# A second expert stage whose scatters add into the output in DRAM, one at a time

## The chip, the cores and the metric

One core of a Trainium2 chip runs the whole program. The metric is the device time of one execution in microseconds. All tensors here are float32.

## The reference

The input x is 4 sequences of 512 tokens of 128 features. Four layers follow each other, each with a layer normalization ahead of it and its result added to x: a gated recurrence, a layer of experts in which each token goes to one of 8 experts, cross-attention with 8 heads against 512 keys, and a second layer of experts. The change lies in the last one:

```python
probs = softmax(x @ router_w.T); token_probs, idx = top_k(probs, 2)
# for every expert e, on the tokens that chose it, with gate g:
y = gelu(x @ wg.T + bg) * (x @ w1.T + b1)      # 512 hidden
acc = acc + (y @ w2.T + b2) * g                # 128 features
out = x + acc
```

So each of the 2048 tokens gets two results, from two different experts, and the output is x plus both.

## The kernel before, in words

Tokens live in X, a tensor of 128 partitions x 16 x 128 in SBUF. While attention runs, each token's normalized row is written twice to a table in DRAM (`slots`), once for each of its two experts, sorted by expert (line 1442). Each row of that table carries the 128 features, the number of the row to which the result belongs (`DEST`) and the gate. For unused places `DEST` is 1e6. `DEST` is written on line 1679: the token's number for the first choice, the token's number plus 2048 for the second.

The function `experts` then works through the table in tiles of 128 rows, each of one expert. There are NT = 39 tiles in the second expert stage, some of which can be empty. Per tile:

- SP loads the tile's rows into `xs` (8 buffers, line 1145) and the expert's weights into `WG` and `W1` (4 buffers each, lines 1149 and 1152). From tile 8 on it first waits until the scatter of the tile eight before has landed (`s_sc`, line 1142).
- TensorE turns the rows (line 1175), multiplies with WG and W1 (line 1180, eight matmul instructions each) and with w2 (line 1211). Its queue is written in the order first half of tile i+1, turn of tile i+2, second half of tile i+1, result of tile i.
- ScalarE does the gelu (line 1243), VectorE the product (line 1272), and then the result `y` (4 buffers): bias (line 1284) and gate (line 1287). Before it overwrites a `y` it waits for the scatter four tiles before (line 1282).
- GpSimd turns `DEST` of tile i+2 into an integer (`take`, line 1310), waits for `y` of tile i (`s_yg`, line 1317), and scatters its 128 rows to the table `byrow` in DRAM by one indirect DMA (line 1319). An index beyond the bounds check is dropped.

As a token's two results go to different rows of `byrow` (2 x 2048 rows), scatters need no order among themselves, and several may be under way.

At the end SP waits for all scatters (line 1155) and reads `byrow` back in four parts (line 1159), VectorE adds both results of each part to X (line 1300), and SP copies each part of X to the output (line 1162). The output in DRAM has the same form as X, so row p * 16 + j of it, seen as 2048 rows, is token row (p, j), the same number as `DEST` of the first choice.

The first expert stage uses the same function with `out` None: 23 tiles, one choice, plain scatters that attention reads back.

Of the kernel before, what the change touches and what calls it, by code (L numbers as in the profile page):

```python
# [22 lines left out]
ALU = mybir.AluOpType  # L23
# [3 lines left out]
P = 128  # L27
SEQS, CHUNKS = 4, 4
TILES = SEQS * CHUNKS
D = 128  # L30
# [20 lines left out]
XS_N = 8  # L51
# [6 lines left out]
def slot_tiles(choices):  # L58
    return choices * TILES + E - 1
# [1021 lines left out]
def experts(nc, sems, chain, bank, layer, X, C, weights, expert_i, slots, byrow, s_w, w_count, out, s_out, start_i=None):  # L1081

    w1, w2, b1, b2, wg, bg = weights
    K = layer + 1
    NT = slot_tiles(K)
# [3 lines left out]
    s_xs, s_ew, s_sc = sems.xs, sems.ew, sems.sc  # L1089
    s_xt, s_xT, s_ha, s_hb, s_ra, s_rb, s_y, s_yb, s_yg, s_take, s_bk = (  # L1090
        sems.xt, sems.xT, sems.ha, sems.hb, sems.ra, sems.rb, sems.y, sems.yb, sems.yg, sems.take, sems.bk)
# [3 lines left out]
    def rounds(n, k):  # L1095

        return len(range(k, T0, n))

    with ExitStack() as ctx:
        def sb(name, shape, dt=F32):  # L1100
            return ctx.enter_context(nc.sbuf_tensor(f"e{layer}_{name}", shape, dt))
# [6 lines left out]
        hT = [sb(f"hT{i}", [P, F]) for i in range(2)]  # L1108
        y = [sb(f"y{i}", [P, D]) for i in range(4)]
        dst = sb("dst", [P, NT], I32)  # L1110
        back = sb("back", [P, CHUNKS, K, 4, D]) if out is not None else None
        block = ctx.enter_context(nc.Block())

        BX, BA, BB, BY = bank[0], bank[1:3], bank[3:5], bank[5:7]
# [2 lines left out]
        def picks(eng, table, name, most, batch, ahead):  # L1117

            found = []

            def pick(i):
                while i >= len(found):
                    lo = len(found)
                    regs = [eng.alloc_register(f"{name}{layer}_{lo + j}") for j in range(min(batch, NT - lo))]
                    eng.load(regs, table[0:1, lo:lo + len(regs)])  # L1125
                    found.extend(nc.snap(r).with_bounds(min_val=0, max_val=most) for r in regs)  # L1126
                return found[i]

            pick(ahead)
            return pick  # L1130

        def col(t, e, k):
            return t[:, bass.ds(e * FT + k, 1)]

        @block.sync
        def _(sp):
            start = picks(sp, start_i, "start", slots.shape[0] - P, PICKS, 0) if start_i is not None else None
            e = picks(sp, expert_i, "expert", E - 1, PICKS, 0)
            for i in range(NT):
                if i >= XS_N:  # L1140

                    sp.wait_ge(s_sc[i % 4], 16 * (rounds(4, i % 4) + (i - XS_N) // 4 + 1))
                    sp.wait_ge(s_yg, T0 + i - XS_N + 1)
                src = slots[i * P:(i + 1) * P, :] if start_i is None else slots[bass.ds(start(i), P), :]
                sp.dma_start(xs[i % XS_N][:, :], src).then_inc(s_xs[i % XS_N], 16)  # L1145
                if gated:
                    if i >= W_N:
                        sp.wait_ge(s_ha, T0 + i - W_N + 1)
                    sp.dma_start(WG[i % W_N][:, :], wg[:, bass.ds(e(i) * F, F)]).then_inc(s_ew[i % W_N], 16)  # L1149
                if i >= W_N:  # L1150
                    sp.wait_ge(s_hb, T0 + i - W_N + 1)
                sp.dma_start(W1[i % W_N][:, :], w1[:, bass.ds(e(i) * F, F)]).then_inc(s_ew[i % W_N], 16)

            for k in range(4):
                sp.wait_ge(s_sc[k], 16 * (rounds(4, k) + len(range(k, NT, 4))))
            if out is not None:
                by_token = byrow.rearrange("(c p j) d -> p c j d", c=K, p=P)
                for g in range(CHUNKS):
                    sp.dma_start(back[:, g, :, :, :], by_token[:, :, 4 * g:4 * g + 4, :]).then_inc(s_xs[g], 16)  # L1159
                for g in range(CHUNKS):  # L1160
                    sp.wait_ge(s_bk, g + 1)
                    sp.dma_start(out[:, 4 * g:4 * g + 4, :], X[:, 4 * g:4 * g + 4, :]).then_inc(s_out, 16)
                sp.wait_ge(s_out, 16 * CHUNKS)

        def landed(eng, i):
            eng.wait_ge(s_xs[i % XS_N], 16 * (rounds(XS_N, i % XS_N) + i // XS_N + 1))
# [93 lines left out]
        @block.vector  # L1260
        def _(dve):
            def rest(i):

                if i >= NT:
                    return
                dve.wait_ge(s_hb, T0 + i + 1)
                if i >= 2:
                    dve.wait_ge(s_y, T0 + i - 1)
                if gated:
                    dve.wait_ge(s_ra, T0 + i + 1)  # L1270
                    for t in range(FT):
                        last = dve.scalar_tensor_tensor(hT[i % 2][:, t * P:(t + 1) * P], BB[i % 2][:, t * P:(t + 1) * P], col(b1, e(i), t),  # L1272
                                                        hg[i % 2][:, t * P:(t + 1) * P], ALU.add, ALU.mult)
                else:
                    for t in range(HALF, FT):
                        last = dve.tensor_scalar(hT[i % 2][:, t * P:(t + 1) * P], BB[i % 2][:, (t - HALF) * P:(t - HALF + 1) * P],
                                                 col(b1, e(i), t), 0.0, ALU.add, ALU.max)
                last.then_inc(s_rb, 1)

            def result(i):  # L1280
                if i >= 4:
                    dve.wait_ge(s_sc[i % 4], 16 * (rounds(4, i % 4) + i // 4))
                dve.wait_ge(s_y, T0 + i + 1)
                dve.tensor_tensor(y[i % 4][:, :], BY[i % 2][:, 0:D], b2[:, bass.ds(e(i) * D, D)], ALU.add).then_inc(s_yb, 1)
                landed(dve, i)
                dve.wait_ge(s_yb, T0 + i + 1)
                dve.tensor_scalar(y[i % 4][:, :], y[i % 4][:, :], xs[i % XS_N][:, GATE:GATE + 1], None, ALU.mult).then_inc(s_yg, 1)  # L1287

            e = picks(dve, expert_i, "expert", E - 1, 20, NT - 1)
            dve.wait_ge(s_w, w_count)  # L1290
            rest(0)
            for i in range(NT):
                rest(i + 1)
                result(i)
            for g in range(CHUNKS if out is not None else 0):

                dve.wait_ge(s_xs[g], 16 * (rounds(XS_N, g) + len(range(g, NT, XS_N)) + 1))
                xg = X[:, 4 * g:4 * g + 4, :]
                for c in range(K):
                    chain.run(dve, dve.tensor_tensor(xg, xg, back[:, g, c, :, :], ALU.add))  # L1300
                dve.sem_inc(s_bk, 1)

        @block.gpsimd
        def _(pool):

            def take(i):

                if i < NT:
                    landed(pool, i)
                    pool.tensor_copy(dst[:, i:i + 1], xs[i % XS_N][:, DEST:DEST + 1]).then_inc(s_take, 1)  # L1310

            take(0)
            take(1)
            for i in range(NT):
                take(i + 2)
                pool.wait_ge(s_take, T0 + i + 1)
                pool.wait_ge(s_yg, T0 + i + 1)

                pool.indirect_dma_start(out=byrow, out_offset=bass.IndirectOffsetOnAxis(  # L1319
                    ap=dst[:, i:i + 1].bitcast(U32), axis=0), in_=y[i % 4][:, :], in_offset=None,  # L1320
                    bounds_check=K * TILES * P - 1, oob_is_err=False).then_inc(s_sc[i % 4], 16)


def attention(nc, top, chain, bank, a, X, C, V, Kq, VW, wr, norm, byrow, plan_i, cum, expert_i, start_i, slots, ffn_loads, s_ffn1):
# [3 lines left out]
    def sem(name):  # L1328
        return top.enter_context(nc.semaphore(f"t_{name}"))

    with ExitStack() as ctx:
        def sb(name, shape, dt=F32):
# [4 lines left out]
        back = sb("back", [P, CHUNKS, 4, D])  # L1337
# [23 lines left out]
        rows = [[sb(f"rows{c}{h}", [P, ROW]) for h in range(2)] for c in range(2)]  # L1361
# [6 lines left out]
        s_rx, s_rt, s_rxT, s_rl, s_rs, s_rex, s_rone, s_rr, s_plan, s_dup, s_free, s_sc, s_link, s_cum = (  # L1368
            sem(n) for n in ("rx", "rt", "rxT", "rl", "rs", "rex", "rone", "rr", "plan", "dup", "free", "sc", "link", "cum"))
# [15 lines left out]
        NT = slot_tiles(2)  # L1385
# [24 lines left out]
        with nc.Block() as block:  # L1410
# [181 lines left out]
            def _(dve):  # L1592
# [78 lines left out]
                def normalize(r, rows):  # L1671
                    for h in range(2):
                        xj = X[:, at(r * 2 + h), :].rearrange("p a n -> p (a n)")
                        last = dve.tensor_scalar(rows[0][h][:, 0:D], xj, mv2[:, h, 0:1], rs2[:, h:h + 1], ALU.subtract, ALU.mult)
                    last.then_inc(s_rx, 1)

                    for c in range(2):
                        for h in range(2):
                            last = dve.tensor_scalar(rows[c][h][:, DEST:DEST + 1], V[:, at(r * 2 + (V_ROW + h))],
                                                     float(c * TILES * P), None, ALU.add)  # L1680
                    link(r, last)

                def shift(r):
# [167 lines left out]
```

## Time and profile before

| | us |
|---|---|
| time, median of 3 runs | 722.04 (720.91 to 724.85) |
| the profiled execution | 723.63, its span 721.8 |
| TensorE busy | 613.2 (85% of the span) |
| VectorE busy | 434.3 (60%) |
| ScalarE busy | 318.4 (44%) |
| GpSimd busy | 179.1 (25%) |
| the 62 scatters of line 1319 on GpSimd | 60.5 busy, 976 ns each |

The span is what the profile covers, from the first instruction to the last event; the time of an execution is a little longer. The second expert stage stands in the last fifth of the span, from 586 us on. An indirect DMA appears twice in a profile: as busy time of GpSimd, which writes its descriptors, and as time to landing, which is counted from the start of that instruction until its semaphore says that all bytes are written.

### The profile page before, as it was taken

What the parts mean: (1) busy time and instruction counts of PE and PEld (TensorE: products, weight loads), DVE (VectorE), ACT (ScalarE), POOL (GpSimd) and SP (SyncE); (2) the same over time, 40 slices, a digit from 0 to 9 for tenths busy, and PEclk for the clock granted to TensorE, in tenths of its full rate; (3) what the DMA queues carried; (4) which work ended last, traced back from release to release, by engine and by line L of the source; (5) the groups of instructions that cost most, each with busy time, mean ns of one, the idle gap of its engine ahead of it and who ended that gap; (6) DMA issues with size and microseconds to landing.
All of it is one profiled execution on the core that took longest, in us unless ns stands there. A gap on an engine that the chain in (4) does not pass through costs nothing. (4 is left out here: it accounts for less than half of the span.)

```text
span 721.8 us, 15976 instructions
## 1 busy us (share of the span) xinstructions
PE 613.2 (85%) x4984; PEld 510.8 (71%) x4984; DVE 434.3 (60%) x1563; ACT 318.4 (44%) x849; POOL 179.1 (25%) x249
## 2 busy tenths in 40 slices
PE   3957799899399568999999999999999229999990
PEld 2546798855299536777777777777777129999990
DVE  6589644564056358766666666666666605555553
ACT  1653353136233225655555555555555014545440
POOL 0056681005346400000102020202020313343431
PEclk9979899979789869999999999999999559999995
DMA  7179209550266270000000000000000047585835
GB/s 231 31 140 199 46 5 171 93 147 30 77 181 194 82 185 1 1 1 6 11 0 15 0 15 0 15 0 15 0 15 0 23 133 246 176 283 179 285 113 174
DMA packets 67305, 63.45 MB, mean 88 GB/s; under 512 B 18285, under 2 KB 49010, under 8 KB 66993
## 3 DMA queue, kind: packets, MB, share of 16 engines
q1 hardware_dynamic: 63728, 56.39, 30.2%
q0 software_dynamic: 3520, 6.35, 2.6%
q8 instruction: 30, 0.49, 0.3%
q14 instruction: 27, 0.21, 0.1%
HBM read 43.75 MB, written 19.89 MB: 88 GB/s over the span
## 5 line engine op out<-in xcount | busy, mean ns | idle before, releaser
L1503 PEld LDWEIGHTS bank<-wide,t_PT 128*128 128x128 f32 x1024 | 131.6, 191 | 54.8 <-issue 47.7
L1503 PE MATMUL bank<-wide,t_PT 128*128 128x128 f32 x1024 | 136.8, 277 | 3.1 <-DVE X L1734 2.7
L1465 PE MATMUL bank<-wide,t_xq 128*128 128x512 f32 x260 | 135.4, 604 | 0.8 <-POOL t_xq L1430 0.8
L1576 ACT ACTIVATE t_PT<-bank 128x512 f32<-128x512 f32 x128 | 76.4, 597 | 126.2 <-PE bank L1518 126.2
L1595 DVE TENSOR_REDUCE t_nmx<-bank 128x1 f32<-128x512 f32 x130 | 89.6, 689 | 54.1 <-PE bank L1465 50.0
L1550 ACT ACTIVATE t_Pr<-bank,t_nmx 128x512 f32<-128x512 f32 x129 | 88.0, 682 | 4.7 <-DVE t_nmx L1595 4.7
L1319 POOL DMA_INDIRECT byrow<-e_y,e_dst x62 | 60.5, 976 | 89.9 <-DVE e_y L1287 73.9
L1272 DVE SCALAR_TENSOR_TENSOR e_hT<-bank,c,e_hg 128x128 f32<-128x128 f32 x156 | 44.1, 344 | 59.3 <-ACT e_hg L1243 57.8
L1518 PE MATMUL bank<-C,t_Pr 128*128 128x128 f32 x512 | 77.4, 274 | 0.0
L1180 PE MATMUL bank<-e_xT,e_W 128*128 128x128 f32 x496 | 70.7, 283 | 1.3 <-DMA e_W<-in_w1a 1.3
L1442 POOL DMA_INDIRECT slots<-t_rows,plan_i x28 | 27.3, 973 | 169.5 <-DVE plan_i L1722 163.1
L1232 ACT ACTIVATE e_xT<-bank 128x128 f32<-128x128 f32 x62 | 17.2, 278 | 116.0 <-PE bank L1175 116.0
L1180 PEld LDWEIGHTS bank<-e_xT,e_W 128*128 128x128 f32 x496 | 64.6, 199 | 1.7 <-ACT e_xT L1232 1.6
L1734 DVE SCALAR_TENSOR_TENSOR X<-bank,t_rec,X 128x128 f32 (+1 forms) x128 | 44.9, 351 | 29.9 <-DVE t_rec L1729 23.3
L1518 PEld LDWEIGHTS bank<-C,t_Pr 128*128 128x128 f32 x512 | 60.4, 142 | 2.7 <-ACT t_Pr L1550 2.7
L1243 ACT ACTIVATE e_hg<-bank,cg 128x128 f32<-128x128 f32 x156 | 44.5, 372 | 1.7 <-PE bank L1180 1.5
L1180 PE MATMUL bank<-e_xT,e_WG 128*128 128x128 f32 x312 | 43.0, 282 | 2.0 <-DMA e_W<-in_w1b 2.0
L1211 PE MATMUL bank<-u,e_hT 128*128 x312 | 41.4, 276 | 1.1 <-DVE e_hT L1272 1.0
L1465 PEld LDWEIGHTS bank<-wide,t_xq 128*128 128x128 f32 x260 | 40.1, 194 | 2.3 <-POOL t_xq L1430 1.2
L1180 PEld LDWEIGHTS bank<-e_xT,e_WG 128*128 128x128 f32 x312 | 39.5, 199 | 2.4 <-issue 2.4
L1175 PE MATMUL bank<-C,e_xs 128*128 128x128 f32 x62 | 17.7, 285 | 26.2 <-DMA e_xs<-slots 26.2
L1211 PEld LDWEIGHTS bank<-u,e_hT 128*128 128x128 f32 x312 | 38.0, 192 | 1.5 <-issue 1.5
(277 smaller groups left out, 910.7 us busy)
## 6 DMA issues: line engine op xcount, KB each, us to landing
slots<-fill SPq DMA_DIRECT2D x10, 1040.0 KB, 15.8
e_WG<-in_wgb SPq DMA_DIRECT2D x39, 256.0 KB, 3.3
e_W<-in_w1b SPq DMA_DIRECT2D x39, 256.0 KB, 3.8
e_W<-in_w1a SPq DMA_DIRECT2D x23, 256.0 KB, 3.1
e_xs<-slots SPq DMA_DIRECT2D x62, 65.0 KB, 3.2
w2a<-in_w2a SPq DMA_DIRECT2D x1, 2048.0 KB, 7.5
u<-in_w2b SPq DMA_DIRECT2D x1, 2048.0 KB, 9.7
e_back<-byrow SPq DMA_DIRECT2D x4, 512.0 KB
```

The costliest lines, as they stand in the source:

```text
L1180: last = pe.matmul(dst[:, (t - lo) * P:(t - lo + 1) * P], w[i % W_N][:, t * P:(t + 1) * P], xT[i % 2][:, :], start=True, stop=True)
L1211: last = pe.matmul(BY[i % 2][:, 0:D], hT[i % 2][:, t * P:(t + 1) * P], w2[:, bass.ds(e(i) * F + t * D, D)], start=(t == 0), stop=(t == FT ...
L1243: last = act.activation(hg[i % 2][:, t * P:(t + 1) * P], BA[i % 2][:, t * P:(t + 1) * P], ACT.Gelu, bias=col(bg, e(i), t))
L1272: last = dve.scalar_tensor_tensor(hT[i % 2][:, t * P:(t + 1) * P], BB[i % 2][:, t * P:(t + 1) * P], col(b1, e(i), t), hg[i % 2][:, t * P:( ...
L1319: pool.indirect_dma_start(out=byrow, out_offset=bass.IndirectOffsetOnAxis(ap=dst[:, i:i + 1].bitcast(U32), axis=0), in_=y[i % 4][:, :], in ...
L1465: pe.matmul(BS[u % 4][:, :], xq[u // HEADS][:, :], Kq[:, hd, :], start=True, stop=True).then_inc(s_s, 1)
L1503: last = pe.matmul(BO[:, 0:D], PT[u % 2][:, t * P:(t + 1) * P], VW[:, u % HEADS, t, :], start=(t == 0), stop=(t == KT_N - 1))
L1518: last = pe.transpose(BT[u % 2][:, t * P:(t + 1) * P], Pr[u % 2][:, t * P:(t + 1) * P], ident)
L1550: act.activation(Pr[u % 2][:, :], BS[u % 4][:, :], ACT.Exp, bias=nmx[:, u:u + 1], accum_out=den[:, u:u + 1]).then_inc(s_e, 1)
L1576: act.activation(PT[u % 2][:, :], BT[u % 2][:, :], ACT.Copy).then_inc(s_pt, 1)
L1595: dve.tensor_reduce(nmx[:, u:u + 1], BS[u % 4][:, :], AX.X, ALU.max, negate=True).then_inc(s_m, 1)
L1734: dve.scalar_tensor_tensor(xj, BO[:, 0:D], rec[:, u:u + 1], xj, ALU.mult, ALU.add).then_inc(s_acc, 1)
```

## The change

The output in DRAM takes the part of `byrow` in the second expert stage. SP copies all of X to the output once, ahead of the loads of tile 2. Each scatter then adds its rows to the output's rows in DRAM (`compute_op` add). As a token's two results now go to the same row, each scatter waits until the one before has landed, and the first one until the copy of X has. The read-back, VectorE's additions and the four last copies are gone. The second choice's `DEST` is now the same number as the first's. In the first expert stage nothing changes.

```diff
@@ sync
             for i in range(NT):
+                if i == 2 and out is not None:
+                    sp.dma_start(out[:, :, :], X[:, :, :]).then_inc(s_out, 16)
                 if i >= XS_N:
...
             for k in range(4):
                 sp.wait_ge(s_sc[k], 16 * (rounds(4, k) + len(range(k, NT, 4))))
-            if out is not None:
-                by_token = byrow.rearrange("(c p j) d -> p c j d", c=K, p=P)
-                for g in range(CHUNKS):
-                    sp.dma_start(back[:, g, :, :, :], by_token[:, :, 4 * g:4 * g + 4, :]).then_inc(s_xs[g], 16)
-                for g in range(CHUNKS):
-                    sp.wait_ge(s_bk, g + 1)
-                    sp.dma_start(out[:, 4 * g:4 * g + 4, :], X[:, 4 * g:4 * g + 4, :]).then_inc(s_out, 16)
-                sp.wait_ge(s_out, 16 * CHUNKS)
@@ vector
                 result(i)
-            for g in range(CHUNKS if out is not None else 0):
-                dve.wait_ge(s_xs[g], 16 * (rounds(XS_N, g) + len(range(g, NT, XS_N)) + 1))
-                xg = X[:, 4 * g:4 * g + 4, :]
-                for c in range(K):
-                    chain.run(dve, dve.tensor_tensor(xg, xg, back[:, g, c, :, :], ALU.add))
-                dve.sem_inc(s_bk, 1)
@@ gpsimd
+            rows = byrow if out is None else out.rearrange("p j d -> (p j) d")
             take(0)
             take(1)
             for i in range(NT):
                 take(i + 2)
                 pool.wait_ge(s_take, T0 + i + 1)
                 pool.wait_ge(s_yg, T0 + i + 1)
-                pool.indirect_dma_start(out=byrow, out_offset=bass.IndirectOffsetOnAxis(
+                if out is not None:
+                    if i:
+                        pool.wait_ge(s_sc[(i - 1) % 4], 16 * (rounds(4, (i - 1) % 4) + (i - 1) // 4 + 1))
+                    else:
+                        pool.wait_ge(s_out, 16)
+                pool.indirect_dma_start(out=rows, out_offset=bass.IndirectOffsetOnAxis(
                     ap=dst[:, i:i + 1].bitcast(U32), axis=0), in_=y[i % 4][:, :], in_offset=None,
-                    bounds_check=K * TILES * P - 1, oob_is_err=False).then_inc(s_sc[i % 4], 16)
+                    bounds_check=TILES * P - 1, oob_is_err=False,
+                    compute_op=ALU.bypass if out is None else ALU.add).then_inc(s_sc[i % 4], 16)
@@ attention, line 1679
-                                                     float(c * TILES * P), None, ALU.add)
+                                                     0.0, None, ALU.add)
```

## Rows read from the trace of the kernel before

**Rows 1.** Windows: us, busy us (instructions) per engine, clock, DMA share, GB/s.
```profile
0.00:30.00 30.00, 17.67 (x64) 10.88 (x65) 15.87 (x74) 10.88 (x28) 0.51 (x6) 0.94 0.53 157
30.00:60.00 30.00, 19.49 (x76) 13.23 (x75) 26.49 (x43) 14.57 (x35) 11.62 (x8) 0.77 0.70 121
...
588.00:600.00 12.00, 9.51 (x58) 9.09 (x59) 2.74 (x10) 4.71 (x14) 0.56 (x3) 0.67 0.93 294
...
597.39:702.96 105.57, 104.55 (x932) 104.20 (x933) 61.01 (x227) 48.95 (x186) 43.21 (x73) 1.00 0.68 212
```

**Rows 2.** Timeline of GpSimd: start, us, line and instruction, idle before and its releaser.
```profile
609.27 0.97 POOL L1319 DMA_INDIRECT byrow<-e_y,e_dst  x1 [1.61 <-DVE e_y L1287]
...
612.06 0.97 POOL L1319 DMA_INDIRECT byrow<-e_y,e_dst  x1 [1.62 <-DVE e_y L1287]
```

**Rows 3.** Chain of waits, from 704.5 us to the end: start, us, what.
```profile
704.73 0.55 DVE e_y L1287
...
706.10 2.08 DMA byrow<-e_y,e_dst
...
708.32 0.38 SPq L1159
...
708.76 5.79 DMA e_back<-byrow
...
714.57 0.70 DVE X L1300
...
718.43 0.69 DVE X L1300
```

**Rows 4.** Timeline of all engines at the stage's start.
```profile
586.39 0.36 SPq L1145 DMA_DIRECT2D e_xs<-slots  x1
...
588.31 0.19 POOL L1310 CAST e_dst<-e_xs 128x1 int32<-128x1 f32 x1 [9.13 <-DMA e_xs<-slots]
...
589.46 0.33 SPq L1145 DMA_DIRECT2D e_xs<-slots  x1
...
590.83 2.05 PE L1180 MATMUL bank<-e_xT,e_WG 128*128 128x128 f32 x8 [1.99 <-DMA e_W<-in_w1b]
...
592.88 1.91 PE L1180 MATMUL bank<-e_xT,e_W 128*128 128x128 f32 x8
...
593.66 0.18 POOL L1310 CAST e_dst<-e_xs 128x1 int32<-128x1 f32 x1 [2.31 <-DMA e_xs<-slots]
...
594.59 1.69 PE L1180 MATMUL bank<-e_xT,e_WG 128*128 128x128 f32 x8
...
596.11 0.27 PE L1175 MATMUL bank<-C,e_xs 128*128 128x128 f32 x1
...
600.53 1.00 POOL L1319 DMA_INDIRECT byrow<-e_y,e_dst  x1 [6.69 <-DVE e_y L1287]
```

**Rows 5.** Line 1442, attention's scatters of rows, 290 to 560 us.
```profile
L1442 POOL DMA_INDIRECT slots<-t_rows,plan_i x24: 957/959/1011, 341.1 to 528.1; - x24
...
DMA to landing us min/median/max: 2.3/2.3/2.6
```

**Rows 6.** Tile e_y, 575 to 722 us: the landings of its scatters.
```profile
DMA to landing us min/median/max: 2.2/3.6/5.7
```

**Rows 7.** DMA queues, 698 to 703.9 us (40 slices, then q0), and 703.9 to 709.
```profile
DMA  1000000000000000910000000000000000090000
...
q0 software_dynamic: 82, 0.11, 6.6%
...
q0 software_dynamic: 64, 0.00, 0.9%
```

**Rows 8.** Line 1319, 698.5 to 699.4 us: one scatter and its landing.
```profile
L1319 POOL DMA_INDIRECT byrow<-e_y,e_dst x1: 974/974/974, 698.8 to 698.8; - x1
...
DMA to landing us min/median/max: 2.2/2.2/2.2
```

More of the change, by code:

```diff
@@ L1110, in experts @@
         dst = sb("dst", [P, NT], I32)
-        back = sb("back", [P, CHUNKS, K, 4, D]) if out is not None else None
         block = ctx.enter_context(nc.Block())
```

## The prediction

> **What bounds the kernel now.** I read the windows of the second expert stage first, then the chain of waits of the last 17 us, then the landings of the transfers that the change touches.
>
> The stage is 39 tiles of 128 rows. From 597.39 to 702.96 us TensorE is busy 104.55 of 105.57 us at a granted clock of 1.00, while the DMA engines are busy 0.68 of the time [rows 1]. The reader sees an engine without gaps: TensorE sets the pace. The pace itself stands in GpSimd's timeline, where two scatters in a row start at 609.27 and 612.06: 2.79 us per tile [rows 2]. The scatters are hidden: they run beside TensorE, and several can be under way at once, since only the buffer `y[i % 4]` and the slot ring `xs` wait for them.
>
> The end is different. In the chain of waits the last scatter starts at 706.10 and lands 2.08 us later, at 708.18. Then the read-back takes from 708.76 for 5.79 us, eight additions of 0.70 us each run on VectorE to 719.12, and the last copy to the output ends the span at 721.8 [rows 3]. From 708.18 to 721.8 is 13.6 us of pure tail.
>
> **The change, part by part.**
>
> Removed: the four read-backs, the eight additions and the four last copies, so the whole 13.6 us tail. Nothing else hides there and nothing becomes late in their place but the scatters themselves. If the scatters kept their pace, the span would end at 708.2 plus the 0.14 us that SP needs to see the landing (708.18 to 708.32 [rows 3]).
>
> Kept at no cost: `DEST` gets 0.0 instead of 2048 added for the second choice, the same instruction count. The smaller bounds check is one immediate value. The bytes written per scatter are the same.
>
> Added, first: a copy of X to the output, 1.05 MB, put into SP's queue ahead of the loads of tile 2. From 588 to 600 us the DMA engines are already 0.93 busy at 294 GB/s [rows 1], so what is queued behind the copy comes 1.05 MB / 294 GB/s = 3.6 us later: rows and weights of tile 2 and all after them. The rows of tile 2 are issued at 589.46 and are there by 593.66, when GpSimd reads their index; TensorE turns them at 596.11 [rows 4]. With 3.6 us more they are there at 597.3, 1.2 us late, and that turn stands in TensorE's queue ahead of tile 0's result, so the first scatter moves from 600.53 [rows 4] by about 1.2 us. Bounds: 0 (the copy shares the engines instead of going first) and 3.6 us. The first scatter's wait for this copy itself costs nothing: issued at about 589.5, it is done well before 600.
>
> Added, second, and this decides: each scatter waits until the one before has landed. The wait stands in GpSimd's queue right ahead of the scatter; behind it stand the next tile's index copy (`take`) and the next scatter. The index copy for tile i+2 is issued before the wait of scatter i, so it is never the late one. VectorE waits for a free `y` four tiles behind, SP for the landing eight tiles behind, TensorE through VectorE: all of these slow down together to the pace of the chain of scatters, if that is slower than 2.79 us.
>
> One link of that chain is the landing time L plus the time from the landing to the next start. The second part can be read at the last scatter: VectorE's multiplication ends at 704.73 + 0.55 = 705.28, the scatter starts at 706.10, so 0.82 us go by between a satisfied wait and the start [rows 3]; in the steady stretch the same step is always there, hidden. GpSimd's descriptor work, 0.96 us in the nearest rows [rows 5], lies inside L, as landing is counted from the start.
>
> L is the unknown. No row of this trace has a scatter that adds. The nearest rows are plain scatters: the 24 scatters of rows that attention issues from 341 to 528 us, on idle DMA engines, took 2.3 us median and 2.6 at most [rows 5]; this stage's own 39, beside the weight loads, took 2.2 / 3.6 / 5.7 us (least, median, most) [rows 6]. Lower bound for L: 2.3, an addition that costs nothing on engines that feel no load. Upper bound: the loaded median with a whole read of 128 rows from DRAM put in series, for which the first load of rows stands, 586.39 to 588.31 or 1.9 us on idle engines [rows 4]: 3.6 + 1.9 = 5.5. Below 2.3 nothing speaks: the chain would have to land sooner than the same bytes without the addition. I take the middle, 3.9. It agrees with a count by parts: the load thins out when the tiles come at 4.7 instead of 2.79 us (the same 0.64 MB per tile), which gives back perhaps half of the 1.3 us between 2.3 and 3.6, and the read of the old rows adds around 0.9.
>
> The Trainium skill ("Collectives: The Full Stack", the section on why ReduceScatter is half of AllGather) says that an addition in the DMA engines costs no arithmetic, only a second read of the same size on the same ring. This case's trace can't confirm it; what it shows is how short the data phase of a scatter is (below), and by that rule L would stay near 3.0. It is the first rival below.
>
> Not every tile carries rows. In the last 5 us two scatters moved 64 packets and 0.00 MB; the two before them 0.11 MB [rows 7]. So 2 of 39 are empty and would take the 2.08 us of the last one; 37 take L.
>
> The sum, for the span: first start 600.5 + 1.2 = 601.7; 38 gaps of 0.82 = 31.2; two empty landings 4.2; end 0.1; together 637.2, plus 37 L. With L = 3.9 this is 637.2 + 144.3 = 781.5 us. The profiled execution took 723.63 us for a span of 721.8, so 1.8 us lie around it, and its time is 1.6 us above the median of the three runs, 722.04; I keep it as the base. Forecast: 783.3 us, against 723.6. Read as a difference: -13.6 for the tail, and about 37 x (0.82 + 3.9 - 2.79) = +71 for the chain, +1.2 for the copy, and about +1 for the empty ones.
>
> The point from which it turns: 637.2 + 37 L = 721.8 gives L = 2.29 us, just the landing of a plain scatter on idle engines. So everything that the addition or the load costs beyond the idle case is loss, 37 times.
>
> **The rivals.**
>
> First: the addition is nearly free. In the stretch with two scatters and no loads, each shows its data only in one or two slices of 0.15 us [rows 7]; a second pass of that adds 0.15 to 0.3 us to the idle 2.3, and the thinner load adds 0.4 instead of 1.3. L = 3.0, span 748.2, time 750 us. For it: the short data phase. Against it: the old rows have to come from DRAM before anything can be written, and a read's answer is missing in that count. 0.22.
>
> Second: the addition is dear: read and write of each row in series on every engine, or the descriptor work of GpSimd, one more source per row, grows from 0.97 us by a good part. L = 5.5, span 637.2 + 203.5 = 840.7, time 842 us. For it: nothing in the trace bounds it; against it: the weight loads leave the engines free more than half of the time then. 0.13.
>
> Third: TensorE's clock falls because it now waits in each tile. At 1.2 GHz the three groups of eight matmuls took 2.05, 1.91 and 1.69 us, with the turn 0.2: 5.9 us per tile [rows 4], above the 4.7 of the chain, so TensorE would set the pace: 708.2 + 38 x (5.9 - 2.79) + 1.2 + 0.1 = 827.7, time 829 us. Against it: where TensorE was busy 0.59 and 0.65 of a stretch (0:30 and 30:60), the granted clock was still 0.94 and 0.77 [rows 1], and at 0.77 a tile needs 2.79 / 0.77 = 3.6 us, less than 4.7; and a TensorE that needs 5.9 us has no gaps left that would keep its clock down. 0.05. The Trainium skill ("TensorE: Matmul & The Clock Gate", the section on HAM oscillation) tells of such a loop, matmul bursts broken by waits, running at half rate again and again; only the time above would show it here.
>
> Fourth, the other side: the chain fits under TensorE. If a waiting GpSimd starts its scatter at once and a lone scatter lands in 2.1 us, a link is 2.9 us or less, the chain hides behind 2.79, and only the tail goes: 708.3 + 1.2 = 709.5, time 711 us. Place: the wait in GpSimd's queue; price nothing while a link stays under 2.79 us; it decides at L = 2.29 with the 0.82 us gap, or L = 1.97 for the full gain. For it: the scatter at 698.85, which carried rows, landed in 2.2 us [rows 8]. Against it: the loads were over by then, and it added nothing. 0.04; and 0.03 that it comes out within the noise, around L = 2.3.
>
> **How the numbers follow.** Forecast (L between 3.2 and 4.9): 0.53. With the rivals 0.22, 0.13, 0.05, 0.04 and 0.03 this makes 1. The range goes from L = 2.8 (637.2 + 103.6 + 1.8 = 743) to L = 5.3 (637.2 + 196.1 + 1.8 = 835): it leaves out the fourth rival and the unchanged case, a little of the first, and about half of the second, some 0.18. Faster by over 0.5% 0.04, within 0.5% (about what a measurement of this kernel can tell from no change) 0.03, slower by over 0.5% 0.93.
>
> **What would show it.** Right: in the changed profile GpSimd's scatters start evenly 4 to 5.5 us apart, idle before each until the landing of the scatter before; TensorE busy some 0.6 of the stage; no additions on line 1300; the span ends within 0.3 us of a scatter's landing; the first scatter starts 0 to 3.6 us after 600.5. Wrong: starts 2.8 to 3.1 us apart and TensorE still without gaps (fourth rival), or a granted clock near 0.5 with TensorE busy throughout (third), or a descriptor phase on GpSimd much above 0.97 us (second).

## The result, and the profile after

The changed kernel takes 796.32 us (median of 4 runs, 792.76 to 799.95) against 721.47 us before: a ratio of 1.102 with a 95% interval of 1.097 to 1.107, 75 us slower. The forecast was 783.3 us in a range of 743 to 835. The profiled execution took 792.76 us, with a span of 791.0 us.

The pace comes first. GpSimd's timeline, first and last scatter of the stage (it answers to [rows 2] and the last line of [rows 4]):

```profile
598.90 1.61 POOL L1313 DMA_INDIRECT out<-e_y,e_dst  x1 [5.20 <-issue]
...
785.96 1.55 POOL L1313 DMA_INDIRECT out<-e_y,e_dst  x1 [1.99 <-DMA out<-e_y,e_dst]
```

38 links in 187.06 us are 4.92 us each, where one tile took 2.79 before. The instruction itself has grown from 0.97 to 1.57 us. The landings of these scatters, by the tile e_y (least, median, most; before: [rows 6]):

```profile
L1313 POOL DMA_INDIRECT out<-e_y,e_dst x39: 1542/1567/1613, 598.9 to 786.0; - x39
...
DMA to landing us min/median/max: 3.2/4.0/4.8
```

The least and the median are up. The trace holds only nine of the 39 landings, so the most says little: the same chain of waits had a most of 6.9 us in e4_y8 and 6.0 us in e9_end_copy below. The end of the chain of waits shows how a link is put together, and what follows at the very end (before: [rows 3]):

```profile
774.24 3.29 DMA out<-e_y,e_dst
...
778.39 3.18 DMA out<-e_y,e_dst
...
782.42 2.68 DMA out<-e_y,e_dst
```

From a landing (774.24 + 3.29 = 777.53) to the next start (778.39) go 0.86 us. GpSimd waits for nothing else: the `y` that it scatters at 778.39 was finished by VectorE at 765.84, 12.6 us before. From the second scatter on each `y` was ready 2.4 us or more ahead of its scatter, from the tenth on more than 11 us. The scatters at 774.24 and 778.39 carry rows and land in 3.2 to 3.3 us, as the weight loads are over; the one at 782.42 is empty and still takes 2.68, 0.60 more than the empty plain one of [rows 3]. TensorE now waits in each tile; a window from 605 to 700 us (columns as in [rows 1]):

```profile
605.00:700.00 95.00, 67.88 (x515) 63.50 (x515) 35.05 (x126) 26.48 (x101) 32.96 (x39) 0.92 0.49 125
```

TensorE is busy 0.71 of it at a granted clock of 0.92, and the DMA engines 0.49 of it. In the last us of the span only GpSimd's queue still has something; its instructions on line 1099, where the block closes (count, least/median/most ns, start), after and then before:

```profile
L1099 POOLq DRAIN  x1: 5012/5012/5012, 785.7 to 785.7; - x1
```

```profile
L1099 POOLq DRAIN  x1: 4435/4435/4435, 705.9 to 705.9; - x1
```

Before, this drain ended at 710.3, hidden under the read-back. Now it ends at 790.7 and the span at 791.0, while the last scatter, empty like the one at 782.42, should have landed near 788.6 (785.96 + 2.68).

The account, by these rows: first start 598.9; 38 gaps of 0.86 are 32.7; the 37 landings with rows are 187.06 - 32.7 - 2.68 = 151.7 us, so 4.10 each; then the drain. This takes a gap of 0.86 us for every link; behind the nine landings that the trace holds it is 0.86 us each time.

### The profile page after: what moved, and what is told of

It is laid out like the page before. It is cut to its first block and busy times, and to the rows that moved or that the text cites. A ratio compares the mean times of both kernels' runs of the same rounds, so it can differ in the third digit from the quotient of the medians.

```text
span 791.0 us, 15957 instructions
## 1 busy us (share of the span) xinstructions
PE 629.2 (80%) x4984; PEld 522.0 (66%) x4984; DVE 430.4 (54%) x1555; ACT 318.4 (40%) x849; POOL 202.2 (26%) x249
## 5 line engine op out<-in xcount | busy, mean ns | idle before, releaser
L1313 POOL DMA_INDIRECT out<-e_y,e_dst x39 | 61.1, 1567 | 125.3 <-DVE e_y L1281 92.9
L1174 PE MATMUL bank<-e_xT,e_W 128*128 128x128 f32 x496 | 76.7, 299 | 1.4 <-DMA e_W<-in_w1a 1.4
L1174 PEld LDWEIGHTS bank<-e_xT,e_W 128*128 128x128 f32 x496 | 71.8, 217 | 1.9 <-ACT e_xT L1226 1.5
L1169 PE MATMUL bank<-C,e_xs 128*128 128x128 f32 x62 | 19.8, 320 | 60.5 <-DMA e_xs<-slots 60.4
L1278 DVE TENSOR_TENSOR e_y<-bank,c 128x128 f32<-128x128 f32 x39 | 11.3, 290 | 85.4 <-DMA out<-e_y,e_dst 84.1
L1174 PE MATMUL bank<-e_xT,e_WG 128*128 128x128 f32 x312 | 45.9, 294 | 14.6 <-DMA e_W<-in_w1b 14.6
L1169 PEld LDWEIGHTS bank<-C,e_xs 128*128 128x128 f32 x62 | 9.4, 151 | 65.4 <-DMA e_xs<-slots 38.7
L1205 PE MATMUL bank<-u,e_hT 128*128 x312 | 46.9, 300 | 1.3 <-DVE e_hT L1266 1.3
```

What stands on the lines that cost most here:

```text
L1174: last = pe.matmul(dst[:, (t - lo) * P:(t - lo + 1) * P], w[i % W_N][:, t * P:(t + 1) * P], xT[i % 2][:, :], start=True, stop=True)
L1205: last = pe.matmul(BY[i % 2][:, 0:D], hT[i % 2][:, t * P:(t + 1) * P], w2[:, bass.ds(e(i) * F + t * D, D)], start=(t == 0), stop=(t == FT ...
L1313: pool.indirect_dma_start(out=rows, out_offset=bass.IndirectOffsetOnAxis(ap=dst[:, i:i + 1].bitcast(U32), axis=0), in_=y[i % 4][:, :], in_ ...
```

## The experiments

The two parts of the change, waiting and adding, make a table of four kernels, and the weight loads a second one. "Link" is the time from first to last start of a scatter, divided by 38; L is the link less 0.86 us. The kernel before was measured again beside the runs: 722.2 us beside e1 to e4, 724.5 beside e5 to e7, 721.8 beside e8 and e9. The ratios are against these.

| kernel | waits | adds | weight loads | link | L | time |
|---|---|---|---|---|---|---|
| before | no | no | yes | 2.78 | | 721.5 |
| e3_free_add | no | yes | yes | 2.83 | | 724.9 |
| e1_plain_wait | yes | no | yes | 4.21 | 3.35 | 769.8 |
| after | yes | yes | yes | 4.92 | 4.06 | 796.3 |
| e2_no_loads | yes | yes | no | 4.08 | 3.22 | 763.0 |
| e8_plain_no_loads | yes | no | no | 3.23 | 2.37 | 731.3 |

**e1_plain_wait.**

```diff
-                    compute_op=ALU.bypass if out is None else ALU.add).then_inc(s_sc[i % 4], 16)
+                    compute_op=ALU.bypass).then_inc(s_sc[i % 4], 16)
```

> The changed kernel with plain scatters in place of the adding ones (the output lacks the sums); copy, order and waits as they are. My theory: a link of the chain is a gap of 0.86 us and a landing L, and of the L of 4.1 us (mean of the row-carrying scatters of the changed kernel) the addition has about 1.0: 0.6 for GpSimd's longer descriptor phase (1.57 against 0.97 us) and 0.4 for reading the old rows; the rest is the plain landing and the load. So the scatters start about 3.9 us apart, L about 3.1, and the time is 796 - 37 x 1.0 = 757 us (750 to 765). Rival, the wait alone is the cost and the addition is nearly free beside the loads: links stay at 4.7 or more, time 788 or more. Rival, the addition is most of it: L falls to the idle 2.3, links 3.2, time 733.

Measured: 769.83 us, ratio to before 1.066 (1.061 to 1.072). GpSimd's timeline:

```profile
600.33 1.00 POOL L1313 DMA_INDIRECT out<-e_y,e_dst  x1 [4.30 <-issue]
...
760.50 0.97 POOL L1313 DMA_INDIRECT out<-e_y,e_dst  x1 [1.98 <-DMA out<-e_y,e_dst]
```

The link is 160.17 / 38 = 4.21 us. The addition is 0.71 us of a link, not 1.0, so the time lies between my number (757, up to 765) and the first rival's (788 or more): the wait with plain scatters alone costs 48 us net of the tail that is gone, the addition 26 us more.

**e2_no_loads.**

```diff
-                if gated:
-                    if i >= W_N:
-                        sp.wait_ge(s_ha, T0 + i - W_N + 1)
+                if gated and i >= W_N:
+                    continue
+                if gated:
...
-                        pe.wait_ge(s_ew[i % W_N], 16 * rounds(W_N, i % W_N) + 32 * (i // W_N + 1))
+                        pe.wait_ge(s_ew[i % W_N], 16 * rounds(W_N, i % W_N) + 32)
```

> The changed kernel without the weight loads from the fifth tile of the second expert stage on (it computes with the wrong weights); rows are still loaded, scatters add and wait as before. My theory: the weight loads beside a scatter cost it 0.8 us of 4.1, so L becomes 3.25 us, links 4.1, and the time is 796 - 37 x 0.8 = 766 us (760 to 772). Rival, the loads don't touch a scatter's landing, and 4.1 us is the price of an adding scatter in itself: 790 to 797 us. Rival, all that is over the idle plain landing of 2.3 us is load: links 3.2, 733 us.

Measured: 762.97 us (1.054, 1.049 to 1.060), landings by the tile e_y:

```profile
DMA to landing us min/median/max: 2.9/3.3/3.3
```

The spread is gone with the weight loads, and the link falls by 0.84 us, to (756.61 - 601.58) / 38 = 4.08. As expected: an adding scatter with only the rows' loads beside it takes 3.3 us, and the weight loads put 0.84 on top of it.

**e8_plain_no_loads.** Both edits together, the fourth corner.

> The changed kernel with plain scatters (the sums are lacking) and without the weight loads from the fifth tile of the stage on (wrong weights): the fourth corner of the table that the changed kernel, e1_plain_wait and e2_no_loads make. My theory: both costs are gone, L is the idle 2.3 us of attention's scatters, a link 0.86 + 2.3 = 3.16 us, the last scatter starts 38 x 3.16 = 120 us after the first, and the time comes near the kernel before: 763 - 37 x 0.95 = 728 us (724 to 733). This also tests the turning point of the prediction, L = 2.29. Rival, the costs don't add (the addition matters only beside loads, or the wait has a cost of its own): links 3.6 or more, 745 us or more.

Measured: 731.30 us (1.014, 1.009 to 1.020). GpSimd's timeline:

```profile
601.35 1.00 POOL L1313 DMA_INDIRECT out<-e_y,e_dst  x1 [4.29 <-issue]
...
723.94 0.97 POOL L1313 DMA_INDIRECT out<-e_y,e_dst  x1 [2.01 <-DMA out<-e_y,e_dst]
```

The link is 3.23 us, L 2.37, near attention's 2.3 of [rows 5]. So the costs nearly add: 2.37 + 0.85 for the addition + 0.98 for the loads is 4.20, against 4.06 measured with both. It also tests the turning point: with L 0.08 us above 2.29 the forecast's sum gives 3 us over before, and 9.5 were measured; of the rest the drain (below) has 2.3 and the longer gap 1.5, and what is left, under 3 us, is no more than executions of one kernel differ.

Where the 0.85 of the addition goes, the DMA queues show: the software queue in the window 605 to 700 us of e8 (29 scatters issued) and of e2 (24 issued), both without the weight loads: packets, MB, share of 16 engines.

```profile
q0 software_dynamic: 928, 1.65, 5.7%
```

```profile
q0 software_dynamic: 3312, 1.30, 15.6%
```

A plain scatter is 32 packets (928 / 29), an adding one 144 (3312 / 23; two in a window of their own are 288). Of the engines' time a plain one has 0.057 x 95 / 29 = 0.19 us, an adding one 0.156 x 95 / 23 = 0.64. So the addition has two prices: 0.59 us of descriptor work on GpSimd, which even an empty scatter pays (2.68 against 2.08), and 0.45 us on the engines. Their sum, 1.04, is a little more than the 0.85 measured; that they overlap in part is argued, not shown.

**e3_free_add.**

```diff
+                if i == 2 and out is not None:
+                    sp.dma_start(byrow[0:TILES * P, :].rearrange("(p j) d -> p j d", p=P), X[:, :, :]).then_inc(s_zero, 16)
...
-                for c in range(K):
-                    chain.run(dve, dve.tensor_tensor(xg, xg, back[:, g, c, :, :], ALU.add))
+                chain.run(dve, dve.tensor_tensor(xg, back[:, g, 0, :, :], back[:, g, 1, :, :], ALU.add))
...
+                    compute_op=ALU.bypass if out is None else ALU.add).then_inc(s_sc[i % 4], 16)
```

> The kernel before with adding scatters but no order among them: a table of 4096 rows as before, its first half filled with X in the place of the copy of the change, its second half with zeros during attention; the read-back stays, and one addition per part does instead of two. My theory: an addition costs nothing where nobody waits for it: GpSimd needs 1.57 + 0.2 us of 2.79, four scatters may be under way, TensorE keeps 2.79 us per tile. The first tiles come 1 to 2 us later for the copy, four additions of 0.7 us are gone, half of them on the path: 720 to 725 us, within 0.5% of before (721.5). Rival, the read of the old rows takes bandwidth from the weight loads and TensorE waits: 730 us or more, with gaps in TensorE in the stage.

Measured: 724.94 us (median of 10), 1.0046 (1.0014 to 1.0077), with GpSimd's 39 scatters at 1.57 us each and a link of 2.83. GpSimd's groups, 580 us to the end:

```profile
L1323 POOL DMA_INDIRECT byrow<-e_y,e_dst x39 | 61.1, 1566 | 44.8 <-DVE e_y L1290 35.8 <-issue 5.9 <-POOL e_dst L1312 3.0
```

As expected: 39 additions that nobody waits for cost little. The run as a whole is 3.3 us slower than the kernel before (1.0 to 5.6), with the copy of X put in and four additions of 0.7 us taken out, so it bounds the price of the additions only roughly; TensorE was busy 92.93 of the 95 us from 605 on, against 94.98 before. In a chain the additions are worth 26 us.

**e4_y8.**

```diff
-        y = [sb(f"y{i}", [P, D]) for i in range(4)]
+        y = [sb(f"y{i}", [P, D]) for i in range(8)]
...
+                if out is not None and i >= 8:
+                    dve.wait_ge(s_sc[i % 4], 16 * (rounds(4, i % 4) + i // 4 - 1))
```

> The changed kernel with 8 buffers for y instead of 4, so VectorE waits for the scatter eight tiles back. The profile of the changed kernel names a VectorE multiplication (tile e_y) as what releases 29 of the 39 scatters, and that VectorE work as waiting for a scatter's landing. My theory: this is a coincidence, as VectorE's wait, addition and multiplication after a landing last 0.86 us, just as long as GpSimd's own way from a landing to its next start; the y finished then is that of three tiles later. So nothing changes: 793 to 800 us, gaps of 0.86 us, and GpSimd is then named as waiting for the DMA. Rival, the row is right and VectorE's work stands in the link: without it a link loses 0.6 to 0.8 us, 766 to 774 us.

Measured: 792.98 us (790.41 to 793.58); the changed kernel had 796.32 (792.76 to 799.95). The waits, longest first, of the changed kernel:

```profile
POOL out L1313 <- DVE e_y L1281: 92.9, 29, 5.0
DVE e_y L1278 <- DMA out<-e_y,e_dst: 84.1, 29, 4.4
```

and of e4:

```profile
POOL out L1315 <- DMA out<-e_y,e_dst: 86.6, 29, 4.8
POOL out L1315 <- DVE e_y L1283: 33.2, 9, 6.0
```

Read without the code, the first pair says that a scatter waits for VectorE, which waits for a scatter. With eight buffers 29 of the waits stand under the DMA and 9 under VectorE, the other way round, and the pace is the same: 783.61 - 596.87 = 186.7 us for 38 links, against 187.1. In the timeline of the changed kernel one sees why:

```profile
765.55 0.29 DVE L1281 TENSOR_SCALAR e_y<-e_y,e_xs 128x128 f32<-128x128 f32 x1
...
765.88 1.56 POOL L1313 DMA_INDIRECT out<-e_y,e_dst  x1 [2.27 <-DVE e_y L1281]
```

After the landing VectorE writes the `y` of three tiles later and is done at 765.84, 0.04 us before GpSimd's own 0.86 us are over. The profile names what ended last, though GpSimd needs that `y` only at 778.39.

**e5_two_chains.**

```diff
+            tables = [byrow] if out is None else [out.rearrange("p j d -> (p j) d")] + list(more)
+            M = len(tables)
...
-                    if i:
-                        pool.wait_ge(s_sc[(i - 1) % 4], 16 * (rounds(4, (i - 1) % 4) + (i - 1) // 4 + 1))
+                    if i >= M:
+                        pool.wait_ge(s_sc[(i - M) % 4], 16 * (rounds(4, (i - M) % 4) + (i - M) // 4 + 1))
...
-                pool.indirect_dma_start(out=rows, out_offset=bass.IndirectOffsetOnAxis(
+                pool.indirect_dma_start(out=tables[i % M], out_offset=bass.IndirectOffsetOnAxis(
...
+                    pool.dma_start(out.rearrange("p j d -> p (j d)"), more[n].rearrange("(p j) d -> p (j d)", p=P),
+                                   accum_op=ALU.add, max_dma_last_dim=8192).then_inc(s_bk, 16)
```

> The changed kernel with two chains: even tiles add into the output, odd tiles into a second table in DRAM (zeros, written during attention); a scatter waits for the one two before it, which adds to the same table. At the end GpSimd adds the second table to the output by one adding DMA of 1 MB, DRAM to DRAM. My theory: the whole loss is that one link (0.86 + 4.1 us) stands in each tile's 2.79 us; over two tiles (5.58 us) it fits, so TensorE sets the pace again, the last scatter starts near 707 to 710, lands 2.7 later, and the end costs 0.9 for the start and 6 to 10 us for the adding DMA: 719 to 727 us. Rival, landings grow when the loads come at full pace again (the changed kernel's 4.1 was measured with thinner loads; above 4.7 a link no longer fits): scatters 3.0 us apart or more, 730 us or more. Rival, the gap and the descriptor phase of GpSimd (1.57 us) themselves limit the pace: not below 0.86 + 1.57 + 0.2 us per tile, which is 2.63 and would not show.

Measured: 729.15 us (median of 10), 1.0062 (1.0028 to 1.0096). The kernel before took 724.49 us beside it. GpSimd's timeline, and the landings of its scatters by the tile e_y:

```profile
600.74 1.62 POOL L1317 DMA_INDIRECT out<-e_y,e_dst  x1 [4.30 <-DVE e_y L1283]
...
713.35 1.54 POOL L1317 DMA_INDIRECT out<-e_y,e_dst  x1 [0.35 <-issue]
716.74 0.91 POOL L1325 DMA_DIRECT2D out<-more  x1 [1.84 <-DMA out<-e_y,e_dst]
```

```profile
DMA to landing us min/median/max: 2.7/5.0/6.1
```

With the chain halved only 4.7 us of loss are left of 75, so the loss was the chain. The pace is 112.61 / 38 = 2.96 us, not quite 2.79. With loads at full pace and two scatters under way the median landing is 5.0 us, over the 4.7 that fits; but not all of the slower pace is the chain's: at 638.50 a scatter starts 7.1 us after the one before, with GpSimd waiting for VectorE's `y`, behind a TensorE that had waited 3.1 us for weights. Why these came late stays open. The time came 2 us above the 719 to 727 expected: the kernel before stood 3 us higher beside this run, and both the pace and the end (8.0 us for the adding DMA, then 3.8 us of closing, which I had not counted) were longer. So the first rival was right in kind: landings do grow at full pace. From 716.05 on the end takes 12.4 us, hardly less than the 13.6 us that the change set out to remove.

**e6_two_late.**

```diff
-                if i == 2 and out is not None:
+                if i == 4 and out is not None:
```

> As e5_two_chains, with the copy of X put ahead of the loads of tile 4 instead of tile 2. In the runs so far the first scatter came 14.2 to 16.6 us after the stage's first load, against 14.1 in the kernel before, and the rows of tile 2 landed 2.5 to 4 us later for the copy. My theory: the copy costs 0 to 2.5 us there; behind tile 3's loads it delays tile 4 instead, which TensorE needs later: the same or up to 1.5 us faster than e5. Rival: its landing then holds up the first scatter: first scatter over 15.5 us after the first load.

Measured: 728.21 us (1.0076, 1.0044 to 1.0108), not to be told from e5. The rival's sign is there: the first scatter starts 15.56 us after the stage's first load (602.35 - 586.79), and GpSimd waits for the copy:

```profile
602.35 1.62 POOL L1317 DMA_INDIRECT out<-e_y,e_dst  x1 [7.89 <-DMA out<-X]
```

**e7_three_late.** As e6 with three tables.

> As e6_two_late with three chains (two more tables) and two adding DMAs one after the other at the end. My theory, if two chains already fit: the pace is the same 2.79 us and the second adding DMA costs 6 to 10 us more: 727 to 735 us. If two chains don't fit (scatters 3.0 us or more apart in e6), the third removes that and this run has the even pace.

Measured: 731.39 us (1.012, 1.005 to 1.019). The pace is (707.28 - 597.75) / 38 = 2.88 us, better than 2.96 but not 2.79, and the second adding DMA costs 8 us more. A third chain doesn't pay.

**e9_end_copy.**

```diff
+            if out is not None:
+                sp.dma_start(byrow[0:P, :], X[:, 0, :]).then_inc(s_out, 16)
+                sp.wait_ge(s_out, 32)
```

> The changed kernel with one more copy at its end: SP, once all scatters have landed, copies 64 KB of X to a scratch table and waits for it (about 2 us). In the changed kernel GpSimd's queue shows a DRAIN of 5.01 us from just before the last scatter to 0.2 us before the span's end, 2.1 us longer than the landing. My theory: this drain ends the span and runs beside the copy, so the span from the last scatter's start to the end stays 5.0 to 5.3 us. Rival, the end is a chain of SP's and something after it takes 2 us whatever is drained: 7 us or more.

Measured, in a single execution: 796.35 us, its span 794.6. The last scatter starts at 789.55 us, and GpSimd's drain of 5.01 us just before it, at 789.3. The end of SP's queue, of the changed kernel and then of this run:

```profile
L1099 SPq DRAIN  x1: 7/7/7, 789.0 to 789.0; - x1
```

```profile
L1099 SPq DRAIN  x1: 7/7/7, 794.1 to 794.1; - x1
```

From 789.55 to 794.6 are 5.05 us, as in the changed kernel (785.96 to 791.0, 5.04), though SP, for its copy, was done about 4.5 us behind the last scatter's start and not 3.0. So SP doesn't end the span. The span ends 0.2 to 0.3 us behind GpSimd's drain in the changed kernel, in e1, in e8 and here; in e8, where the drain lasts 4.44 us, that is 4.46 us behind the last scatter's start.

## Why the prediction was right, and where it was off

**The mechanism.** The chain of scatters set the pace, as forecast: links of 4.92 us where 4 to 5.5 were expected, GpSimd idle until each landing, TensorE busy 0.71 where "some 0.6" was named, no additions on VectorE. e5 shows that nothing else of size stood behind it.

**L, the term that decided, was mis-sized.** Taken as 3.9, measured 4.10: 37 x 0.20 = 7.4 us too little. The middle between its bounds came close, but no row gave that middle, and the count by parts behind it had one part wrong in kind: it gave the addition 0.9 us for reading the old rows and left GpSimd's descriptor work at 0.96 us. e2 and e8 show 0.85 us, of which that work is the larger part: it grew to 1.57 us, the sign that I had given to the second rival. That 0.9 and 0.85 lie so close is luck. The loads' part, half of 1.3 us, was 0.84.

**The gap.** 0.82 us from one row of the kernel before, 0.86 measured: 38 x 0.04 = 1.5 us.

**The empty tiles and the end.** I gave both empty scatters the plain 2.08 us and the end 0.1. The one whose landing shows takes 2.68, and what follows the last one's start is GpSimd's drain, 5.0 us instead of 2.2: together 3.4 us that the sum lacked. The drain was in the trace before, hidden under the tail. This was a step missed: where a tail is taken away, what lies under it comes out. So the sign that the span ends within 0.3 us of a landing did not come; it ended 2.4 us behind the last.

**The copy.** The rows of tile 2 did come 4.0 us late (3.6 forecast): 593.51 - 582.26 = 11.25 us after the first load, against 7.27 before [rows 4]. What it cost the first scatter, 1.2 us forecast, was 2.5 in this execution and 0.1 to 0.5 in e1 to e4 (14.2 to 14.6 us from first load to first scatter, against 14.14) and 1.1 in e9. Beside this the stage as a whole began 4.1 us earlier in this execution than in the one before, which is no effect of the change: e1 and e2, with the same code ahead of it, began at 585.7 and 587.3. Both together make -2.8 us against the forecast's start, and the first scatter, at 598.90, lies ahead of the 600.5 to 604.1 that I had named. The early stage is luck for the forecast.

Sum: 7.4 + 1.5 + 3.4 - 2.8 = 9.5 us, which is 791.0 less 781.5. The median lies 3.6 us above the profiled execution.

**The rivals.** First, the addition nearly free: wrong as a price in a chain, 0.71 to 0.85 us where 0.15 to 0.3 were named, while outside of one e3 finds little. The rule behind it (the Trainium skill, "Collectives: The Full Stack", why ReduceScatter is half of AllGather) names the second read as what an addition costs. For rows of 512 bytes these runs show more: 3.4 times the engine time (0.19 to 0.64 us), 144 packets for 32, and GpSimd's descriptor work on top. Second, the addition dear: its sign came, the longer descriptor phase, but L was 4.10 and not 5.5. Third, the clock: 0.92 from 605 to 700 us, with stretches at the lower level (eight matmuls took 1.92 us at 761.86 and 1.06 us at 764.71), but each `y` was ready long before its scatter, so it set nothing. Its price of 5.9 us was a little low, as the group of 1.69 us ran in a stretch with a granted clock of 0.62. Fourth, the fit under TensorE: with its landing of 2.1 and the gap of 0.82 a link is 2.92 us, which is not under 2.79, so it could not have hidden the whole chain; and e8 had L = 2.37 with neither addition nor weight loads, and was still 1.4% slower than before. The turn lies where the sum put it or a little lower.

## What to carry to other kernels

Before transfers are put in order one behind the other, compare a whole link with the pace of the stage: landing under load, plus the way from a landing to the next start. Here that was 4.92 us against 2.79, 38 times, to save a tail of 13.6 us once. If the order is needed, split the chain over as many destinations as make a link fit, and count what joining them costs. And look in the queues for what a tail hides before taking it away.

Ask first which pairs need the order at all. A tile holds rows of one expert, and a token's two results come from different experts, so two tiles of the same expert never add to the same row. Waits between the tiles of different experts would do; no run here tried that.

## What the runs showed of the hardware

- An adding scatter of 128 rows of 512 bytes keeps GpSimd 1.57 us (plain 0.97), is 144 packets (plain 32), has 0.64 us of each engine (plain 0.19), and lands in 3.3 us without weight loads beside it (plain 2.3). An empty one takes 2.68 us (plain 2.08), and its packets are there all the same: 288 for the last two of the changed kernel, with 0.00 MB (before 64).
- Weight loads of 0.5 MB per tile beside it put 0.84 us on an adding landing and 0.98 on a plain one, at 125 and 152 GB/s in all in the window from 605 to 700 us.
- From a landing to the start of the next scatter on GpSimd 0.86 us go by.
- GpSimd's drain at the end of this stage lasted 5.01 us from just before an adding scatter's start, 4.44 from a plain one's; at the end of the first expert stage of the kernel before, 3.49.
- An adding DMA of 1 MB, DRAM to DRAM, landed in 8.0 us in e5.
